# Attention in 64-row products on both row halves: one combined query-key matrix, a constant one in place of channel 0, probabilities that weight tokens, and logits kept without a DMA

## The chip, the cores and the metric

One core of a Trainium2 chip runs the whole program. The metric is the device time of one execution in microseconds. TensorE multiplies and writes PSUM (8 banks of 128 partitions x 512 fp32), VectorE, ScalarE and GpSimd do elementwise work, SyncE issues most DMAs. In the rows PE is TensorE (PEld its weight loads), DVE VectorE, ACT ScalarE, POOL GpSimd, SP SyncE. L749 is line 749 of the kernel before.

## The reference

Eight images of 32x32 pixels with 64 channels go through a deformable convolution, one attention head and a mixture of experts. What matters here is the attention and the router's logits:

```python
x = x + deform_conv(group_norm(x))                 # 8 x 1024 tokens x 64
t = to_tokens(x);  n = layernorm(t)                # over the 64 channels, no gain, no bias
q, k, v = n @ Wq + bq, n @ Wk + bk, n @ Wv + bv    # 64 wide
s = (q @ k.T) / 8, masked causally                 # 1024 x 1024 per image
t = t + softmax(s) @ v
n2 = layernorm(t);  logits = n2 @ gate_w.T + gate_b    # 32 experts
# per expert: softmax over the tokens, the 8 largest, expert MLP on their weighted sum, scattered back
```

A layer-normed token sums to zero over its channels, so its channel 0 is minus the sum of the others. That is why a one may take its place: with W[c] - W[0] as weights for c > 0 and the bias as row 0, the product is the same.

## The kernel before

Every engine runs a program written out by hand. The main loop has ten turns, b = 0 to 9, of 36 steps each. Turn b convolves image b, starts the attention of image b-1 and ends the attention of image b-2; `pe_turn`, `act_turn`, `dve_turn` and `pool_turn` put their pieces at numbered steps, each engine executes strictly in that order, and semaphores tie the engines together. There are no queues that reorder anything.

The convolution in a turn is 8 pieces: SyncE loads `stage` (3 in flight), ACT makes column weights (L554, L557), DVE multiplies them into `wring` (L708, three per piece), PE mixes image rows (`mix_rows`, L844, 12 products of 64 rows onto 32 columns each, alternately from partitions 0-63 and 64-127, into PSUM banks 0 and 1), ACT copies them to `zring` (L564), and PE accumulates them (`conv_pair`, L877, 96 rows onto 64 columns). Beside it the next image's offsets are made: PE L267 and L274, ACT L287, DVE L295, ACT L306 and L309 (each 128x1280).

The attention of one image, in order of steps:
- step 8: PE transposes `ln` (L788), ACT copies it as two 64x512 pieces to `channels`, which holds 64 channels and a row of ones (L589, twice)
- step 11: PE makes queries and keys at once (L803, 65 rows x 128 columns, 2 x 512 tokens), then the values (L808, 8 products); ACT copies q (L601) and v (L604), DVE copies k (L669), 64x1024
- steps 13, 15, 18, 26, 29, 32, 35, 39: `pe_score`, query block t = 0 to 7 of 128 queries against (t+1) x 128 keys: L749 with 64 rows, `qT` as weights, and a bf16 product that adds the mask (L752). DVE takes the negated maximum (L673), ACT the exponential with its row sum (L613), PE transposes the probabilities (L762), ACT copies them to `pT` (L583). A block waits for the exponential of the block before (`ex`), but the last image alternates two pairs of banks
- steps 21, 32, 39, 46: `pe_values`, L774, v weighted by `pT`; then ACT copies the sum `oT` (L626), PE transposes it (L832, step 11 of the next turn), DVE divides (L678, L682) and adds to the tokens (L685)
- then the second layernorm, its transposes and copy (L788, L589), the logits (L826, 65 rows onto 32 columns, 2 x 512), ACT L622 to `channels`, and SyncE's DMA L512 to `logits`; `pe_score` of the next image waits at t = 3 for L622

An fp32 product stands in the trace as two matmul instructions, a transpose or a bf16 product as one. After turn 9 `unless_near` reads a flag (a slow path for large offsets isn't taken), and `route`, `mlp` and `combine` finish; `route` begins when every engine has left the block, SyncE after the last logits have landed (`s["lg_ok"]`).

## Time and profile before

| | |
|---|---|
| median of 3 runs | 641.45 us (637.41 to 652.61) |
| profiled execution | 635.87 us |
| its span, first to last instruction | 634.0 us |
| mean granted TensorE clock | 0.88 |
| DVE, ACT, POOL busy | 49%, 47%, 23% of the span |
| turns with convolution | until about 492 us |
| last image's attention alone | about 503 to 568 us |
| route, MLP, combine | from 581.17 us |

The span is cut below by the start of a row, in microseconds from the first instruction. Busy PE counts a matmul from its start to its modelled end, so products that run side by side count once; the distance between the starts of two rows says what a piece costs.

### The profile page before, as it was taken

The page shows a single profiled execution, that of the slowest core. Times are in us where ns is not written, and L with a number is a line of the kernel's source. Part 1 is how long each engine was busy: PE and PEld are TensorE (multiplying, and loading weights), DVE is VectorE, ACT ScalarE, POOL GpSimd, SP SyncE. Part 2 cuts the span into 40 slices and gives each one's busy share as a digit, 9 for nine tenths or more (in the row PEclk, how much of TensorE's full clock was granted, in tenths as well). Part 3 has the DMA queues.
Part 4 walks back from the last instruction along what each step waited for, and adds up shares of the span by engine and source line. Part 5 has one row for each costly group of instructions (what it writes and reads, how often), then busy time and mean ns, then how long its engine had stood idle before and what let it go on. Part 6 is the DMA issues. An engine that isn't in the chain of part 4 may idle for free. (4 is left out here: it accounts for less than half of the span.)

```text
span 634.0 us, 13534 instructions
## 1 busy us (share of the span) xinstructions
PE 522.0 (82%) x5665; PEld 345.4 (54%) x5665; DVE 310.8 (49%) x444; ACT 296.6 (47%) x544; POOL 146.1 (23%) x121
## 2 busy tenths in 40 slices
PE   2508797999899989997999999999989799934594
PEld 1205564666556655674666566656665554422464
DVE  2125565575646566646666565535472541112124
ACT  1215444665466557565656655456554423312210
POOL 4200052033304341414331333300340330031000
PEclk9999877999979999999999999779999855585569
DMA  9389896684547356755773674645600000003706
GB/s 216 81 184 219 188 232 158 143 193 97 135 114 182 91 137 158 160 131 124 163 155 80 169 167 100 135 113 138 149 5 9 2 1 0 8 2 78 229 3 132
DMA packets 32282, 75.79 MB, mean 120 GB/s; under 512 B 21718, under 2 KB 23639, under 8 KB 25879
## 3 DMA queue, kind: packets, MB, share of 16 engines
q1 hardware_dynamic: 27336, 72.85, 49.8%
q10 hardware_dynamic: 4880, 2.01, 1.3%
q8 instruction: 47, 0.77, 0.5%
q14 instruction: 19, 0.16, 0.1%
HBM read 64.69 MB, written 7.01 MB: 113 GB/s over the span
## 5 line engine op out<-in xcount | busy, mean ns | idle before, releaser
L708 DVE TENSOR_TENSOR wring<-stage 96x640 f32<-96x640 f32 x192 | 160.8, 866 | 113.7 <-ACT stage L557 103.0
L877 PE MATMUL psum<-wring,zring 96*64 96x160 f32 (+4 forms) x1728 | 146.6, 305 | 18.4 <-DVE wring L708 18.3
L877 PEld LDWEIGHTS psum<-wring,zring 96*64 96x64 f32 x1728 | 114.7, 147 | 45.8 <-issue 43.3
L749 PE MATMUL psum<-kT,qT 64*128 64x512 f32 (+2 forms) x192 | 89.3, 576 | 15.4 <-ACT prob L613 8.4
L583 ACT ACTIVATE pT<-psum 128x512 f32<-128x512 f32 (+2 forms) x96 | 46.7, 487 | 93.0 <-PE psum L762 92.6
L564 ACT ACTIVATE zring<-psum 96x768 f32<-96x768 f32 x64 | 51.5, 805 | 75.2 <-PE psum L844 75.2
L673 DVE TENSOR_REDUCE negmax<-psum 128x1 f32<-128x128 f32 (+3 forms) x64 | 48.4, 757 | 75.0 <-PE psum L752 74.6
L844 PE MATMUL psum<-kern,img 64*32 64x192 f32 x1536 | 63.0, 363 | 7.9 <-ACT img L213 3.7
L749 PEld LDWEIGHTS psum<-kT,qT 64*128 64x128 f32 x192 | 34.4, 207 | 46.5 <-issue 34.1
L762 PE MATMUL psum<-const,prob 128*128 128x128 f32 x288 | 52.5, 295 | 6.0 <-ACT pT L583 6.0
L613 ACT ACTIVATE prob<-psum,negmax 128x128 f32<-128x128 f32 (+3 forms) x64 | 47.0, 734 | 5.9 <-DVE negmax L673 4.9
L554 ACT ACTIVATE stage<-stage,const 96x384 f32<-96x384 f32 x64 | 38.7, 604 | 19.1 <-DMA stage<-near 19.1
L774 PE MATMUL psum<-pT,v 128*64 128x128 f32 x576 | 46.6, 297 | 1.2 <-ACT pT L583 1.2
L844 PEld LDWEIGHTS psum<-kern,img 64*32 64x32 f32 x1536 | 30.9, 115 | 27.3 <-issue 11.8
L252 POOL TENSOR_SCALAR gs<-gs 64x1 f32<-64x1 f32 x8 | 8.6, 1077 | 160.9 <-DVE gs L244 160.9
L774 PEld LDWEIGHTS psum<-pT,v 128*64 128x64 f32 x576 | 38.3, 148 | 8.3 <-issue 6.5
L762 PEld LDWEIGHTS psum<-const,prob 128*128 128x128 f32 x288 | 32.8, 149 | 17.4 <-issue 15.7
L1235 POOL TENSOR_TENSOR norm_tmp<-tok,rn_small 128x512 f32<-128x512 f32 x8 | 8.3, 1041 | 142.6 <-DVE rn_small L1216 142.6
L557 ACT ACTIVATE stage<-stage 96x384 f32<-96x384 f32 x64 | 33.1, 517 | 0.8
L256 POOL TENSOR_SCALAR img<-img,gs 64x1024 f32<-64x1024 f32 x8 | 30.3, 3783 | 0.9
L788 PE MATMUL psum<-const,ln 128*128 128x128 f32 x64 | 12.6, 332 | 19.7 <-POOL ln L1245 13.7
L1235 POOL TENSOR_TENSOR norm_tmp<-tok,an_small 128x512 f32<-128x512 f32 x8 | 8.3, 1040 | 85.1 <-DVE an_small L1216 53.7
(116 smaller groups left out, 579.6 us busy)
## 6 DMA issues: line engine op xcount, KB each, us to landing
stage<-near SPq DMA_DIRECT2D x192, 288.0 KB, 4.9
w<-in_w SPq DMA_DIRECT2D x1, 2080.0 KB
tok<-in_x SPq DMA_DIRECT2D x8, 256.0 KB, 5.7
img<-img SPq DMA_DIRECT2D x8, 256.0 KB, 3.1
images<-img SPq DMA_DIRECT2D x8, 256.0 KB, 3.7
w<-in_w SPq DMA_DIRECT2D x1, 2048.0 KB
near<-tents SPq DMA_DIRECT2D x32, 45.0 KB
shifts<-offT SPq DMA_DIRECT2D x8, 128.0 KB, 5.1
```

Of the source, the lines that this page charges most:

```text
L554: act.activation(dx, dx, ACT.Abs, bias=cst("negx")[0:KX, 0:1]).then_inc(f["abs"], 1)
L557: act.activation(dx, dx, ACT.Relu, bias=1.0, scale=-1.0).then_inc(f["tx"], 1)
L564: act.activation(zring[0:KX, q % ZRING].rearrange("p (s e) f -> p e s f", e=2), psum[0:KX, 0:2, 0:2 * K * C].rearrange("p e (s f) -> p e s ...
L583: act.activation(pT[:, t % DEEP, j * P:(j + nb) * P], psum[:, prob_bank(n, a), 0:nb * P], ACT.Copy).then_inc(s["pe"], 1)
L613: act.activation(prob[:, t % 2, 0:(t + 1) * P], wide(t, a)[:, 0:(t + 1) * P], ACT.Exp, bias=negmax[:, t:t + 1], accum_out=rsum[:, 0, t:t + ...
L673: dve.tensor_reduce(negmax[:, t:t + 1], wide(t, a)[:, 0:(t + 1) * P], AX.X, ALU.max, negate=True).then_inc(s["mx"], 1)
L708: dve.tensor_tensor(rows[:, ky, :, place], stage[0:KX, q % STG, ky, 1:, :], stage[0:KX, q % STG, ky, 0, :].unsqueeze(1).to_broadcast([KX, ...
L749: pe.matmul(psum[:, score_bank(t, a) + h, 0:n], qT[:, t * P:(t + 1) * P], kT[:, h * HB:h * HB + n], start=True, stop=(h < t // 4))
L762: ins = pe.transpose(psum[:, prob_bank(n, a), m * P:(m + 1) * P], prob[:, t % 2, (j + m) * P:(j + m + 1) * P], ident)
L774: ins = pe.matmul(psum[C * h:C * h + C, 7, t // 2 * P:(t // 2 + 1) * P], v[:, j, :], pT[:, (t + h) % DEEP, j * P:(j + 1) * P], start=(j == ...
L844: ins = pe.matmul(psum[W * kx:W * kx + W, e, n * K * C:(n + 1) * K * C], img[C * e:C * e + C, b % 2, row, :], kern[C * e:C * e + C, kx, :] ...
L877: ins = pe.matmul(psum[C * e:C * e + C, 2 + half, (lo % 16) * W:(lo % 16 + n) * W], zring[0:KX, q % ZRING, i % 2 * 2 + e, ky * C:(ky + 1) ...
```

## The change

- The layernorm writes `u` (two images deep), channels 1 to 63; channel 0 is a one, set at the start. `ln2` is written directly (POOL's copy L538 is gone). Transposed, `keys` holds the even token blocks on partitions 0-63 and the odd ones on 64-127, in one 128x512 copy.
- At the start DVE subtracts W[0] from the weights, PE multiplies query and key weights into one matrix, ACT scales it into `wA` (twice, for both row halves), and PE waits for that ahead of turn 0.
- `asked` = `wA` x `keys`: two products of 64 rows, one on each row half, into two banks, copied by ACT and DVE, 128x512 each. The keys are `keys` itself.
- A score block is two products, even key blocks on rows 0-63 into one bank, odd ones on rows 64-127 into the next. For even t the second bank gets one block more, filled by a bf16 product of large negative numbers. Maximum and exponential read both banks, (t // 2 + 1) x 128 columns of each.
- No values are made: `pT` weights `u`. Its one gives the sum of the probabilities, so the exponential has no row sum. In place of the 4 transposes L832 there are 4 fp32 products of 130 columns with the value weights; DVE takes the reciprocal from their result.
- The logits are two products on both row halves, and ACT writes them to their place with the bias; DMA L512 and its waits are gone. In the slow path the loops are written out.

```diff
-        wqk = sb("wqk", [C + 1, 2 * C])
-        wv = sb("wv", [C + 1, C])
-        gate = sb("gate", [C + 1, E])
+        wrow = sb("wrow", [P, 2, WCOLS])
+        gate = sb("gate", [P, E + 1])
...
-        ln = sb("ln", [P, NT, C])
-        channels = sb("channels", [P, T])
-        lnT = channels[0:C + 1, :]
-        now = slice(P - E, P)
-        qT = sb("qT", [C, T])
-        kT = sb("kT", [C, T])
-        v = sb("v", [P, NT, C])
+        u = sb("u", [P, 2, NT, C])
+        keys = sb("keys", [P, HB])
+        keys2 = sb("keys2", [P, HB])
+        wA = sb("wA", [P, P])
+        asked = sb("asked", [P, 2, HB])
...
-            return psum[:, score_bank(t, a):score_bank(t, a) + 2, :].rearrange("p a q -> p (a q)")
+            n = (t // 2 + 1) * P
+            return psum[:, score_bank(t, a):score_bank(t, a) + 2, 0:n]
+
+        def column(j):
+
+            return (j % 2) * HB + j // 2 * P
...
-        def keep_channels(act, done):
-            blocks = lnT[0:C, :].rearrange("c (q h p) -> c q h p", h=2, p=P)
-            for h in range(2):
-                ins = act.activation(blocks[:, :, h, :], psum[C * h:C * h + C, 4, :].rearrange("c (q p) -> c q p", p=P),
-                                     ACT.Copy)
-            ins.then_inc(done, 1)
+        def keep_channels(act, kept, done):
+            act.activation(kept[:, :], psum[:, 4, :], ACT.Copy).then_inc(done, 1)
...
-                keep_channels(act, s["lnT"])
+                keep_channels(act, keys, s["lnT"])
             if n == AT_QKV + 1:
                 act.wait_ge(s["qk"], ONE + a + 1)
-                act.activation(qT[:, :], wide(0, a)[0:C, :], ACT.Copy, scale=scale).then_inc(s["q_sb"], 1)
-                act.wait_ge(s["v_mm"], ONE + a + 1)
-                act.wait_ge(s["pv"], ONE + a * (NT // 2))
-                act.activation(v.rearrange("p t f -> p (t f)"), psum[:, 6, :], ACT.Copy).then_inc(s["v_sb"], 1)
+                act.activation(asked[:, 0, :], psum[:, 4, :], ACT.Copy).then_inc(s["q_sb"], 1)
...
-                if t == 0:
-                    act.wait_ge(s["rs"], ONE + a)
-
-                act.activation(prob[:, t % 2, 0:(t + 1) * P], wide(t, a)[:, 0:(t + 1) * P], ACT.Exp,
-                               bias=negmax[:, t:t + 1], accum_out=rsum[:, 0, t:t + 1]).then_inc(s["ex"], 1)
+                act.activation(prob[:, t % 2, :].rearrange("p (h n) -> p h n", h=2)[:, :, 0:(t // 2 + 1) * P], wide(t, a),
+                               ACT.Exp, bias=negmax[:, t:t + 1]).then_inc(s["ex"], 1)
...
-                act.wait_ge(s["lg_ok"], ONE + 16 * a)
-                act.activation(channels[now, :], wide(0, a)[now, :], ACT.Copy).then_inc(s["lg_sb"], 1)
+                act.activation(logits[group][rows, :].rearrange("e (q h p) -> e h q p", h=2, p=P),
+                               psum[rows, 4:6, :].rearrange("e h (q p) -> e h q p", p=P), ACT.Identity,
+                               bias=gate[rows, E:E + 1]).then_inc(s["lg_sb"], 1)
...
-                dve.tensor_copy(kT[:, :], psum[C:P, 4:6, :].rearrange("c a q -> c (a q)")).then_inc(s["k_sb"], 1)
+                dve.tensor_copy(asked[:, 1, :], psum[:, 5, :]).then_inc(s["k_sb"], 1)
...
+                dve.reciprocal(share, weighted[:, :, :, C]).then_inc(s["rs"], 1)
...
-            for h in range(t // 4 + 1):
-                n = min(HB, (t + 1) * P - h * HB)
-                pe.matmul(psum[:, score_bank(t, a) + h, 0:n], qT[:, t * P:(t + 1) * P], kT[:, h * HB:h * HB + n],
-                          start=True, stop=(h < t // 4))
-
-            pe.matmul(wide(t, a)[:, t * P:(t + 1) * P], exact[:, 0, :], exact[:, 1, :], start=False, stop=True).then_inc(s["sc"], 1)
+            bank, i, odd = score_bank(t, a), t // 2, t % 2
+            query = slice(i * P, (i + 1) * P)
+            for h in range(2):
+                n = (i + 1 - (h > odd)) * P
+                if n:
+                    pe.matmul(psum[:, bank + h, 0:n], asked[C * h:C * h + C, odd, query],
+                              keys[C * h:C * h + C, 0:n], start=True, stop=(h != odd), skip_group_check=True)
+            if not odd:
+
+                pe.matmul(psum[:, bank + 1, query], exact[:, 0, :], exact[:, 2, :], start=(t == 0), stop=True,
+                          skip_group_check=True)
+            pe.matmul(psum[:, bank + odd, query], exact[:, 0, :], exact[:, 1, :], start=False, stop=True,
+                      skip_group_check=True).then_inc(s["sc"], 1)
...
-                    ins = pe.matmul(psum[:, 4 + h, :], wqk[:, :], lnT[:, h * HB:(h + 1) * HB],
+                    ins = pe.matmul(psum[:, 4 + h, :], wA[C * h:C * h + C, :], keys[C * h:C * h + C, :],
                                     start=True, stop=True)
                 ins.then_inc(s["qk"], 1)
-                pe.wait_ge(s["pe"], ONE + a * NCK)
-                for t in range(NT):
-                    ins = pe.matmul(psum[:, 6, t * C:(t + 1) * C], lnT[:, t * P:(t + 1) * P], wv[:, :],
-                                    start=True, stop=True)
-                ins.then_inc(s["v_mm"], 1)
...
-                    ins = pe.matmul(psum[now, 4 + h, :], gate[:, :], lnT[:, h * HB:(h + 1) * HB],
-                                    start=True, stop=True)
+                    ins = pe.matmul(psum[logit_place(a)[1], 4 + h, :], gate[C * h:C * h + C, 0:E],
+                                    keys2[C * h:C * h + C, :], start=True, stop=True)
                 ins.then_inc(s["lg"], 1)
             if n == AT_OUT:
                 pe.wait_ge(s["oT"], ONE + a + 1)
+                pe.wait_ge(s["pe"], ONE + (a + 1) * NCK)
                 for q in range(4):
-                    ins = pe.transpose(psum[:, 7, q * P:(q + 1) * P], oT[:, q * P:(q + 1) * P], ident)
+                    ins = pe.matmul(psum[:, 6 + q // 2, q % 2 * 2 * VW:(q % 2 + 1) * 2 * VW], oT[:, q * P:(q + 1) * P],
+                                    wrow[:, 0, WV:], start=True, stop=True)
...
-                        keep_logits(sync, b - 3)
...
+                act.wait_ge(s_amm, 1)
+                act.activation(wA[:, :], psum[:, 4, 0:P], ACT.Copy, scale=scale).then_inc(s_asb, 1)
...
+                dve.tensor_tensor(wrow[:, 0, :], wrow[:, 0, :], wrow[:, 1, :], ALU.subtract).then_inc(s_less, 1)
...
+                pe.wait_ge(s_less, 1)
+                pe.matmul(psum[:, 4, 0:P], wrow[0:C, 0, WQ:WQ + P], wrow[0:C, 0, WK:WK + P],
+                          start=True, stop=True).then_inc(s_amm, 1)
+                pe.wait_ge(s_asb, 1)
```

How the order moves. First PE (TensorE), between the end of image a-1's attention and the first score block of image a, step 46 of the one and steps 8 to 13 of the other. Before:

```order
L774 MATMUL psum<-pT,v 64x128 x15
L877 MATMUL psum<-wring,zring 64x160 x6
L832 MATMUL psum<-const,oT 128x128 x4
L803 MATMUL psum<-channels,wqk 128x512 x2
L808 MATMUL psum<-wv,channels 128x64 x8
L877 MATMUL psum<-wring,zring 64x160
L877 MATMUL psum<-wring,zring 64x128
L877 MATMUL psum<-wring,zring 64x32
L877 MATMUL psum<-wring,zring 64x160 x4
L749 MATMUL psum<-kT,qT 128x128
L752 MATMUL psum<-exact 128x128
```

And with the change:

```order
L774 MATMUL psum<-pT,u 64x128 x15
L874 MATMUL psum<-wring,zring 64x160 x6
L828 MATMUL psum<-wrow,oT 128x130 x4
L803 MATMUL psum<-keys,wA 128x512 x2
L874 MATMUL psum<-wring,zring 64x160
L874 MATMUL psum<-wring,zring 64x128
L874 MATMUL psum<-wring,zring 64x32
L874 MATMUL psum<-wring,zring 64x160 x4
L745 MATMUL psum<-keys,asked 128x128
L749 MATMUL psum<-exact 128x128
L751 MATMUL psum<-exact 128x128
```

The eight value products between queries and convolution are gone, the transposes have become products, and one bf16 product is added.

DVE (VectorE) at the same place. Before:

```order
L708 TENSOR_TENSOR wring<-stage 96x5x128 x2
L678 RECIPROCAL rsum<-rsum 128x8
L708 TENSOR_TENSOR wring<-stage 96x5x128
L682 TENSOR_TENSOR att<-psum,rsum 128x512
L685 TENSOR_TENSOR tok<-tok,att 128x512
L669 COPY kT<-psum 64x1024
```

And with the change:

```order
L701 TENSOR_TENSOR wring<-stage 96x5x128 x3
L673 RECIPROCAL rsum<-psum 128x8
L675 TENSOR_TENSOR att<-psum,rsum 128x512
L678 TENSOR_TENSOR tok<-tok,att 128x512
L663 COPY asked<-psum 128x512
```

The reciprocal now stands behind the last `wring` product of the piece and behind PE's result, directly in front of the division.

PE at score block t = 4 of a turn. Before:

```order
L749 MATMUL psum<-kT,qT 128x512
L749 MATMUL psum<-kT,qT 128x128
L752 MATMUL psum<-exact 128x128
L762 MATMUL psum<-const,prob 128x128 x4
L234 MATMUL psum<-mv,const 64x2
```

And with the change:

```order
L745 MATMUL psum<-keys,asked 128x384
L745 MATMUL psum<-keys,asked 128x256
L749 MATMUL psum<-exact 128x128
L751 MATMUL psum<-exact 128x128
L762 MATMUL psum<-const,prob 128x128 x4
```

The 640 columns are the same; now 384 of them stand on one row half and 256 on the other.

## Rows read from the trace of the kernel before

**Rows 1.** The page, busy time by engine.
```profile
PE 522.0 (82%) x5665; PEld 345.4 (54%) x5665; DVE 310.8 (49%) x444; ACT 296.6 (47%) x544; POOL 146.1 (23%) x121
```

**Rows 2.** Windows: stretch, length, busy of five engines, granted clock, DMA share, GB/s.
```profile
286.70:345.20 58.50, 54.25 (x656) 36.19 (x656) 36.15 (x52) 35.52 (x66) 18.28 (x14) 1.00 0.61 140
...
503.00:554.10 51.10, 46.68 (x157) 26.02 (x159) 11.30 (x17) 15.49 (x33) 6.39 (x7) 0.50 0.01 3
...
403.90:421.00 17.10, 16.94 (x146) 11.12 (x152) 9.25 (x14) 7.34 (x17) 6.30 (x6) 0.50 0.46 105
```

**Rows 3.** Timeline of PE, score blocks t = 3 and 7: start, us, work.
```profile
302.91 1.12 PE L749 MATMUL psum<-kT,qT 64*128 64x512 f32 x2
303.96 0.23 PE L752 MATMUL psum<-exact 128*128 128x128 bf16 x1
304.03 0.50 PE L762 MATMUL psum<-const,prob 128*128 128x128 f32 x3
...
322.56 1.98 PE L749 MATMUL psum<-kT,qT 64*128 64x512 f32 x4
```

**Rows 4.** Timeline of PE, the row mixing and what follows it.
```profile
335.50 0.87 PE L844 MATMUL psum<-kern,img 64*32 64x192 f32 x24
...
336.29 1.75 PE L774 MATMUL psum<-pT,v 128*64 128x128 f32 x28
```

**Rows 5.** Timeline of all engines, end of one attention to first score block.
```profile
338.30 0.60 ACT L626 ACTIVATE oT<-psum 128x512 f32<-128x512 f32 x1 [1.02 <-PE psum L774]
...
339.01 0.65 PE L832 MATMUL psum<-const,oT 128*128 128x128 f32 x4
...
339.50 1.88 PE L803 MATMUL psum<-channels,wqk 65*128 65x512 f32 x4
...
341.22 1.89 PE L808 MATMUL psum<-wv,channels 65*128 65x64 f32 x16
...
341.69 0.82 DVE L708 TENSOR_TENSOR wring<-stage 96x640 f32<-96x640 f32 x1 [3.81 <-ACT stage L557]
...
343.04 1.10 PE L877 MATMUL psum<-wring,zring 96*64 96x160 f32 x14
...
343.87 1.23 DVE L669 COPY kT<-psum 64x1024 f32<-64x1024 f32 x1
...
345.24 0.46 PE L749 MATMUL psum<-kT,qT 64*128 64x128 f32 x2 [1.10 <-DVE kT L669]
```

**Rows 6.** Groups by form: busy us, mean ns, idle before.
```profile
L1430 DVE COPY hT<-psum 128x512 f32<-128x512 f32 x4 | 2.8, 691 | 21.6 <-PE psum L1398 21.6
L678 DVE RECIPROCAL rsum<-rsum 128x8 f32<-128x8 f32 x8 | 1.5, 193 | 1.4 <-ACT prob L613 1.4
```

**Rows 7.** Timeline of ACT, the copy of the logits.
```profile
301.56 1.02 ACT L622 ACTIVATE channels<-psum 32x1024 f32<-32x1024 f32 x1
```

**Rows 8.** Timeline, last image: values, logits, their DMA, start of `route`.
```profile
513.67 3.51 PE L808 MATMUL psum<-wv,channels 65*128 65x64 f32 x16
...
571.95 3.62 PE L826 MATMUL psum<-channels,gate 65*32 65x512 f32 x4 [1.28 <-ACT channels L589]
...
576.66 0.51 SPq L512 DMA_DIRECT2D logits<-channels  x1
...
581.22 1.22 DVE L1261 TENSOR_REDUCE r_nmx<-logits 128x1 f32<-128x1024 f32 x1 [15.03 <-PEq L1092]
```

**Rows 9.** Timeline, first product of turn 0 and ACT's last column weights ahead of it.
```profile
48.15 1.55 PE L877 MATMUL psum<-wring,zring 96*64 96x128 f32 x12 [16.26 <-DVE wring L708]
...
49.17 0.52 ACT L557 ACTIVATE stage<-stage 96x384 f32<-96x384 f32 x1
```

**Rows 10.** Timeline of PE, block t = 0 of images 3 and 5, block 3 of image 5.
```profile
286.74 0.46 PE L749 MATMUL psum<-kT,qT 64*128 64x128 f32 x2 [1.10 <-DVE kT L669]
...
403.79 0.64 PE L749 MATMUL psum<-kT,qT 64*128 64x128 f32 x2 [1.10 <-DVE kT L669]
...
424.93 1.09 PE L749 MATMUL psum<-kT,qT 64*128 64x512 f32 x2 [0.35 <-ACT channels L622]
```

More of the change, by code:

```diff
@@ L39 @@
 REACH = 5
+WQ, WK, WV = 0, P, 2 * P
+VW = C + 1
+WCOLS = WV + 2 * VW
 def constants():
@@ L962, in pool_again @@
             pool.wait_ge(s["g_d"], ONE + K * B)
-            with pool.Fori(B, 2 * B) as a:
+            for a in range(B, 2 * B):
                 pool_norm(pool, a, ONE + a)
@@ L1033, in dve_again @@
             dve.sem_inc(s["x1"], B)
-            with dve.Fori(B, 2 * B) as a:
+            for a in range(B, 2 * B):
                 for n in range(STEPS):
@@ L1078, in pe_again @@
             pe.wait_ge(s["g_x1"], ONE + B)
-            with pe.Fori(B, 2 * B) as a:
+            for a in range(B, 2 * B):
                 for n in range(STEPS):
```

126 lines of the change are left out of this document (66 added, 60 removed).

## The prediction

> **What bounds the kernel now.** I read the page's busy times first: PE is busy 82% of the span and no other engine half of it [rows 1]. [...] Last I read one turn in order of time, because an engine that is 93% busy may still stand in a chain where its own work is cover. It does at one place: the first score block began 1.10 us late because DVE's copy of the keys was late, although the value products had run in front of it [rows 5]. So PE time is worth its full price from block 3 on, and little between step 11 and block 0.
>
> **Score blocks.** Block 3 streams 512 columns and takes 303.96 - 302.91 = 1.05 us; block 7 streams 1024, and its run is 1.98 against 1.12 us, 0.86 more [rows 3]. That is 1.68 ns a column and a fixed 0.19 us a block. With the change a block costs what its longer half streams, 128 x (t // 2 + 1) columns, if the halves run side by side. Do they? Nothing here shows 64 rows onto 128 columns, but L844 alternates row halves and banks in the same way onto 32: 24 instructions of 192 columns at 0.84 ns are 3.9 us one by one, 1.3 us if only the three column groups overlapped, and took 336.29 - 335.50 = 0.79 [rows 4]. So the row halves overlap, and I take it for 128 columns too. Bounds: nothing saved, or half of all columns. Blocks 3 to 7 are shorter by 256, 256, 384, 384 and 512 columns, 1792 x 1.68 ns = 3.0 us, less 0.07 us for each of two more bf16 products (304.03 - 303.96) [rows 3]: 2.9 us an image. Their waits for exponentials are covered by convolution, and I take off 1 us over all for block 7 of image 6, which nothing soon waits for. Images 0 to 6: 19 us. Blocks 0 to 2 stand in front of waits already, and the maximum and exponential of even blocks get 128 columns more while the row-sum reads go: nothing either way.
>
> [...]
>
> **Queries, keys, values.** On PE this part loses a lot: L808 343.04 - 341.22 = 1.82 us, and half of L803's 341.22 - 339.50 = 1.72. Against it the 4 transposes (0.49 us) become 8 instructions; priced like L808's, 1.82/16 = 0.11 each, they are 0.91, so +0.4 [rows 5]. Net 2.3 us less PE work. But what stands behind it waits for another chain: `oT` copied from 338.30, ACT's zring, tents and column weights, DVE's `wring` at 341.69, division, addition, key copy until 345.10, PE at 345.24 [rows 5]: 6.94 us. In it only the last copy shrinks, from 1.23 us to 0.69 (128x512 out of PSUM), and the reciprocal, which stood ahead, joins with 0.19 plus a hand-over, 0.25 [rows 6]. So block 0 comes 0.3 us earlier, not 2.3, and PE's wait grows from 1.1 to about 1.1 + 2.3 - 0.3 = 3.1 us, in two parts, since L877 at step 13 needs that same `wring`, which ends at 342.5 [rows 5]. Bounds 0 and 2.3 us an image; the rows decide for 0.3. Six images: 1.7 us. Image 0 has no such chain before it; I take 2 us.
>
> **Logits.** L826 has L803's form of four 512-column instructions and halves, 0.86 us. Block 3 waits for ACT's L622, which began at 301.56, ended at 302.58, and PE was at block 3 at 302.91 [rows 7, 3]. ACT was busy with stage pieces ahead of it, so only this 0.3 us is sure. Bounds 0.3 and 0.86; five images at 0.3 and one without convolution beside it at 0.8: 2 us. ACT's saved copies (one `channels` copy in each stage, v, half of q) and POOL's lie beside PE; I count them nowhere but at the end.
>
> **The last image**, at half clock. Values 3.5 us go, and half of the queries and keys, which have the form of L826 and like it take 3.4 us without the tail [rows 8]: 5.2 in all. The products for `oT` add 0.9, and since DVE's division and copy take their place as the thing waited for I leave 1 us: 3.3. Score blocks: all eight are shorter by 2048 columns, at twice 1.68 ns 6.9 us, less four bf16 products at 0.1: 6.5. Image 6's logits 1.7. With half as much PE work the exponentials will show at some blocks: -1. Together 10.5 us.
>
> **The end.** The last logits: one copy less, 0.6; product 3.6 to 1.9, 1.7; then from the DMA's issue to the first `route` work 581.22 - 576.66 = 4.56 us [rows 8], of which the barrier, about 0.5, remains, so 4.0; reciprocal and products of 130 columns give 0.6 back. 5.7 us.
>
> **The start.** PE now waits ahead of turn 0 for `wA`, which ACT makes behind its third pair of column weights, ended 49.69. That is about 0.3 us later 50.0, where PE began at 48.15 [rows 9]: 1.9 us lost, since PE then works without a pause up to the offsets that everything after waits for. Bounds 0 and 1.9; I take 1.9. The subtraction on DVE and 350 KB more weights fall into DVE's and PE's first idle time.
>
> **Sum.** 19 + 1.7 + 2 + 2 + 10.5 + 5.7 - 1.9 = 39 us from the span of 634.0, so 595; with the 1.9 us around it the profiled time of 635.9 becomes 597. The median shown is 0.9% above that execution, so I predict 601.
>
> **Rivals.**
> *The waits follow (0.12).* ACT and DVE, at 36 of 58 us, take up in every turn what PE gives. For it: the wait at block 0, and waits on exponentials. Against: from block 3 on PE hardly waits. If only a third of the 19 us passes, the time is 601 + 13 = 614.
> *The halves don't run side by side, or the change doesn't do what it says (0.08).* Then the blocks, logits and query products save nothing and 32 bf16 products add 2 us; left are 3.7 for the chain, the values of the last image, the DMA and the copy, less the start: about 6 us, time 635, within 2%. Against it: rows 4.
> *The clock falls more often (0.09).* After the 1.10 us wait of image 5 the clock was 0.50 from 403.9 to 421.0 [rows 2], and blocks 0 to 3 took 21.1 us where image 3 took 16.2 [rows 10]: 5.0 us lost on 17.1, 0.29 us per us at half clock. The same wait of image 3 left the clock at 1.00. The new wait is 3.1 us. An extra 50 us at half clock over the turns would cost 15, time 616. [...]
> *The same, and slower (0.04).* It decides from 39/0.29 = 135 us more of half clock, some 20 us in each of seven turns: all but the densest part. For that no fall may be caught again before the next score blocks, as one was at 421.0; at 250 us more the time is 634 - 39 + 73, near 675.
> *The clock rises in the last image (0.06).* For it: PE does the same work closer together. Against it: 46.7 busy of 51.1 us didn't lift it before [rows 2]. At full clock half of what is left of its streaming goes too, another 12 us: 589.
>
> **Chances.** Likeliest case 0.61, 601 with its own range 590 to 612. A measurement here tells about 2% from no change. Faster by more: 0.61 + 0.12 + 0.09 + 0.06 = 0.88; same 0.08; slower 0.04. The range 586 to 624 takes in the first two rivals on the faster side whole and leaves out the last tails.
>
> **What would show it.** Right: block 7 takes about 1.05 us, block 3 about 0.63, products on the two halves starting within 0.05 us of each other; the row of block 0 shows a wait for DVE's `asked` near 1.4 us with another ahead of L877 on `wring`; turns of about 55 us; `route` within 1 us of ACT's last logits row. Wrong: block 7 near 1.9; a granted clock well under 0.88 over the turns; new waits for exponentials ahead of blocks 4 to 7.

## The result and the profile after

The changed kernel takes 600.8 us (median of 10 runs, 590.97 to 610.52) where the kernel before, run beside it, takes 644.4 (637.41 to 658.45): ratio 0.928, 95% interval 0.921 to 0.935. Medians are those of all runs, while each ratio and its interval compare only the faster runs of both kernels (those within 1.5% of the fastest of their kernel). The profiled execution took 600.93 us, its span is 599.1 against 634.0, 34.9 us less. Stretches of the clock and distances between rows are read from this one execution of each kernel; over all runs of the changed kernel the mean granted clock lies between 0.82 and 0.89, so the pattern of its falls is not the same in each. First the page's busy times, answering to [rows 1]:

```profile
PE 476.0 (79%) x5651; PEld 325.2 (54%) x5651; DVE 306.2 (51%) x446; ACT 278.5 (46%) x457; POOL 141.5 (24%) x113
```

PE lost 46 us of busy time and still leads; the span lost 35. The distances between score blocks 0 say where, with the forecast's terms sorted to the same stretches:

| stretch (to block 0 of image ...) | before | after | less | forecast |
|---|---|---|---|---|
| start to 0 | 111.9 | 111.4 | 0.5 | 0.1 |
| 0 to 6, six turns | 352.0 | 334.1 | 17.9 | 20.6 |
| 6 to 7 | 53.3 | 50.7 | 2.6 | 5.7 |
| 7 to route | 64.1 | 50.5 | 13.6 | 12.9 |
| route to the end | 52.8 | 52.4 | 0.4 | 0 |

Windows of the changed kernel (columns as in [rows 2]): one turn, the longest stretch at half clock in a turn, and two stretches of the last image:

```profile
279.30:334.20 54.90, 49.72 (x654) 34.13 (x655) 35.23 (x52) 33.25 (x55) 18.18 (x13) 0.97 0.62 147
...
389.20:406.30 17.10, 16.93 (x158) 11.75 (x164) 9.48 (x14) 6.69 (x13) 5.48 (x5) 0.50 0.44 107
...
498.40:515.50 17.10, 13.75 (x61) 7.27 (x60) 5.36 (x7) 6.14 (x11) 4.46 (x4) 0.50 0.01 1
515.50:532.50 17.00, 10.99 (x97) 7.12 (x93) 4.90 (x7) 7.24 (x11) 0.00 (x0) 1.00 0.00 1
```

A turn takes 54.9 instead of 58.5 us. The last image, at 0.50 from 502.9 to 554.1 us before, rose to the full clock at 515.5. Score blocks 3 (of image 4) and 7 (of image 3), timeline of PE, against [rows 3]:

```profile
350.06 0.70 PE L745 MATMUL psum<-keys,asked 64*128 64x256 f32 x4 [1.41 <-ACT logits L614]
350.70 0.23 PE L751 MATMUL psum<-exact 128*128 128x128 bf16 x1
```

```profile
312.80 1.13 PE L745 MATMUL psum<-keys,asked 64*128 64x512 f32 x4
313.86 0.23 PE L751 MATMUL psum<-exact 128*128 128x128 bf16 x1
```

350.70 - 350.06 = 0.64 and 313.86 - 312.80 = 1.06 us, as forecast (0.63 and 1.05); the two halves of block 7 start 7 ns apart. Block 3 now waits 1.41 us for ACT's logits. The chain to block 0 of image 4, all engines, against [rows 5]:

```profile
327.68 0.60 ACT L620 ACTIVATE oT<-psum 128x512 f32<-128x512 f32 x1 [1.01 <-PE psum L774]
...
328.39 1.16 PE L828 MATMUL psum<-wrow,oT 128*128 128x130 f32 x8
...
329.48 1.13 PE L803 MATMUL psum<-keys,wA 64*128 64x512 f32 x4
...
330.54 1.10 PE L874 MATMUL psum<-wring,zring 96*64 96x160 f32 x14
330.94 0.58 ACT L599 ACTIVATE asked<-psum 128x512 f32<-128x512 f32 x1
331.07 0.82 DVE L701 TENSOR_TENSOR wring<-stage 96x640 f32<-96x640 f32 x1 [3.92 <-ACT stage L560]
331.81 0.20 DVE L673 RECIPROCAL rsum<-psum 128x8 f32<-128x8 f32 x1
332.05 0.69 DVE L675 TENSOR_TENSOR att<-psum,rsum 128x512 f32<-128x512 f32 x1
...
333.38 0.68 DVE L663 COPY asked<-psum 128x512 f32<-128x512 f32 x1
...
334.21 0.46 PE L745 MATMUL psum<-keys,asked 64*128 64x128 f32 x2 [2.57 <-DVE asked L663]
```

From the start of ACT's copy `oT` to block 0 pass 334.21 - 327.68 = 6.53 us, 6.94 before: 0.41 less, although 2 us of PE work are gone. The rest stands in the wait, now 2.57 us. L874 ahead of it did not wait. After this wait the clock fell to 0.50 in each of the seven turns, for 10, 10, 3.4, 3.4, 3.4, 17 and 13.7 us; before, in three. In the changed kernel these stretches start within 2 us behind block 0, but for the first of the three of 3.4 us: it started at 228.8, 5.9 us behind block 0 of image 2. Block 0 of image 0, which has no such chain ahead, waits too: 2.23 us for DVE's copy, where the kernel before had no wait.

### The profile page after: what moved, and what is told of

The parts are those of the page before. It is cut to its first block and busy times, and to the rows that moved or that the text cites. A ratio compares the mean times of both kernels' runs of the same rounds, so it can differ in the third digit from the quotient of the medians.

```text
span 599.1 us, 13359 instructions
## 1 busy us (share of the span) xinstructions
PE 476.0 (79%) x5651; PEld 325.2 (54%) x5651; DVE 306.2 (51%) x446; ACT 278.5 (46%) x457; POOL 141.5 (24%) x113
## 5 line engine op out<-in xcount | busy, mean ns | idle before, releaser
L701 DVE TENSOR_TENSOR wring<-stage 96x640 f32<-96x640 f32 x192 | 156.9, 846 | 113.3 <-ACT stage L560 106.8
L874 PE MATMUL psum<-wring,zring 96*64 96x160 f32 (+4 forms) x1728 | 154.1, 317 | 19.4 <-ACT wA L1147 17.3
L874 PEld LDWEIGHTS psum<-wring,zring 96*64 96x64 f32 x1728 | 121.6, 156 | 52.5 <-issue 32.7
L745 PE MATMUL psum<-keys,asked 64*128 64x128 f32 (+3 forms) x240 | 57.8, 520 | 27.6 <-DVE asked L663 17.5
L667 DVE TENSOR_REDUCE negmax<-psum 128x1 f32<-128x256 f32 (+3 forms) x64 | 52.6, 821 | 50.1 <-PE psum L751 49.6
L762 PE MATMUL psum<-const,prob 128*128 128x128 f32 x288 | 52.4, 294 | 8.6 <-ACT pT L586 6.2
L605 ACT ACTIVATE prob<-psum,negmax 128x256 f32<-128x256 f32 (+3 forms) x64 | 50.5, 788 | 9.7 <-DVE negmax L667 9.3
L774 PE MATMUL psum<-pT,u 128*64 128x128 f32 x576 | 46.0, 294 | 1.2 <-ACT pT L586 1.2
L745 PEld LDWEIGHTS psum<-keys,asked 64*128 64x128 f32 x240 | 22.1, 211 | 42.2 <-issue 34.2
L774 PEld LDWEIGHTS psum<-pT,u 128*64 128x64 f32 x576 | 37.7, 146 | 8.1 <-issue 6.3
L297 DVE TENSOR_TENSOR tents<-offT,const 128x1536 f32<-128x1536 f32 x8 | 14.1, 1759 | 26.0 <-ACT offT L289 26.0
L1235 POOL TENSOR_TENSOR norm_tmp<-tok,an_small 128x512 f32<-128x512 f32 x8 | 8.3, 1042 | 79.9 <-DVE an_small L1216 54.3
```

What stands on the lines that cost most here:

```text
L605: act.activation(prob[:, t % 2, :].rearrange("p (h n) -> p h n", h=2)[:, :, 0:(t // 2 + 1) * P], wide(t, a), ACT.Exp, bias=negmax[:, t:t + ...
L667: dve.tensor_reduce(negmax[:, t:t + 1], wide(t, a), AX.XY, ALU.max, negate=True).then_inc(s["mx"], 1)
L701: dve.tensor_tensor(rows[:, ky, :, place], stage[0:KX, q % STG, ky, 1:, :], stage[0:KX, q % STG, ky, 0, :].unsqueeze(1).to_broadcast([KX, ...
L745: pe.matmul(psum[:, bank + h, 0:n], asked[C * h:C * h + C, odd, query], keys[C * h:C * h + C, 0:n], start=True, stop=(h != odd), skip_grou ...
L762: ins = pe.transpose(psum[:, prob_bank(n, a), m * P:(m + 1) * P], prob[:, t % 2, column(j + m):column(j + m) + P], ident)
L774: ins = pe.matmul(psum[C * h:C * h + C, 7, t // 2 * P:(t // 2 + 1) * P], u[:, a % 2, j, :], pT[:, (t + h) % DEEP, j * P:(j + 1) * P], star ...
```

## The experiments

Three questions: is it the overlap of the row halves that shortened the turns; what does the wait at block 0 cost, as a wait and through the clock; and why did the start and the end give other sums than forecast. "Block 0 to block 0" is again the distance of two starts.

**Both halves on one row half.**

```diff
-                pe.matmul(psum[:, bank + h, 0:n], asked[C * h:C * h + C, odd, query],
-                              keys[C * h:C * h + C, 0:n], ...
+                pe.matmul(psum[:, bank + h, 0:n], asked[0:C, odd, query],
+                              keys[0:C, 0:n], ...
```

> The changed kernel with both products of every score block on rows 0 to 63 (the odd key blocks are scored with the even blocks' keys and queries, so the probabilities are others; nothing else differs). Theory (the overlap of the two row halves is what shortened the blocks, and behind block 3 a shorter block passes in full): block 7 of image 3 goes from 1.05 us back to about 1.9, block 3 from 0.64 to about 1.05, the turn of that image from 54.9 to about 57.9, and the time rises by 19 us in the turns and up to 6.5 in the last image, to 622 to 627. Rival (the waits follow, most of the 35 us came from the removed pieces): the blocks lengthen, but ACT and DVE were the pace, so the turn stays within 1 us of 54.9 and the time rises by less than 8 us.

632.2 us, ratio to before 0.981 (0.969 to 0.992). Window of one turn, at full clock, and block 7 in it (timeline of PE):

```profile
229.30:287.40 58.10, 51.66 (x654) 35.47 (x654) 36.91 (x52) 33.24 (x55) 17.07 (x13) 1.00 0.58 139
```

```profile
265.19 1.98 PE L745 MATMUL psum<-keys,asked 64*128 64x512 f32 x4
267.10 0.23 PE L751 MATMUL psum<-exact 128*128 128x128 bf16 x1
```

Same instructions, 1.91 us in place of 1.06 and a turn of 58.1 in place of 54.9: 3.2 us a turn is what the overlap is worth, and it passes whole (block 7 alone lost 0.85). ACT and DVE, at 33 and 37 of 58 us, were not the pace. The ratio to the kernel before says that the two are within 3% of each other: without the overlap most of the gain is gone. The time rose by 31 us, more than the 25 expected. Three of the six turns took 60.8 to 63.7 us, with the clock at half for 51 us in the six; as the changed kernel has 48 us there, this doesn't account for all of it, and the rest stays open.

**The copy that block 0 waits for, first.**

```diff
-            if n == AT_QKV + 2:
+            if n == AT_QKV + 1:
                 dve.wait_ge(s["qk"], ONE + a + 1)
                 dve.tensor_copy(asked[:, 1, :], psum[:, 5, :])
```

> The changed kernel with one edit: DVE copies its half of the combined product (asked, L663) at step 12, ahead of the next piece's first weights, the reciprocal, division and addition, which it followed. Theory (block 0 comes late only because of what stands ahead of that copy): the wait of block 0 falls from 2.57 us to under 1, block 0 of image 4 starts about 1.9 us earlier behind the end of the convolution products; block 0's maximum then waits for division and addition in its place, so of the 1.9 us about 1.2 remain, 1.2 us a turn from block 0 of one image to that of the next, 8 us over seven turns, or a few us more if the clock then falls in fewer than seven turns. Rival (the chain merely moves on: the maximum and the probabilities wait behind the division): turns stay at 54.9 within 0.3 us, time unchanged.

603.1 us, ratio 0.938 (0.931 to 0.945): no gain. Block 0 did come early, 3.94 us behind `oT` (329.73 to 333.67) instead of 6.53. But the turns from images 1 to 4 got longer. Windows of the turn from there on and of its stretch at half clock, then PE's waits (us in total, times, longest):

```profile
333.70:391.70 58.00, 52.05 (x655) 35.42 (x655) 35.75 (x52) 33.56 (x55) 17.71 (x13) 0.91 0.59 137
341.20:351.40 10.20, 9.60 (x82) 6.37 (x90) 5.53 (x7) 4.32 (x8) 3.14 (x2) 0.50 0.65 147
```

```profile
PE psum L745 <- ACT prob L605: 21.7, 20, 2.0
```

The wait came back in pieces: blocks 1 and 2 wait for exponentials (1.94 and 1.25 us), and on DVE block 0's maximum (337.13) stands behind division (334.28) and addition (335.00). And the clock was at half for 10.2 us in each turn from image 1 on, instead of 3.4 in the middle ones. The first turn, at full clock, took 48.7 us: its end comes early and its start, without a chain ahead of it, doesn't. Neither theory had the clock; the next runs take the two apart.

**Products in the wait.** A tile `zero` is set at the start; bank 2 holds the convolution's sum, to which zeros may be added.

```diff
+            if t == 0 and not alone(a):
+                for _ in range(8):
+                    pe.matmul(psum[:, 2, 0:P], ident, zero[:, :], start=False, stop=True, ...)
             if t == 0:
                 pe.wait_ge(s["q_sb"], ONE + a + 1)
```

> The changed kernel with eight fp32 products of 128 columns that add zeros, in front of block 0 of images 0 to 6, where PE stands 2.57 us; they cost about 8 x 0.215 = 1.7 us at full clock and lie within the wait. Theory (the pause sends the clock down, at 0.29 us per us of half clock): the granted clock stays at 1.00 behind block 0 in most turns, against stretches of 10, 10, 3.4, 3.4, 3.4, 17 and 13.7 us at 0.50 in the changed kernel; 61 us x 0.29 = up to 18 us less by that price, but 3.4 us stretches lie where PE waits anyway, so I expect 6 to 15 us less. Rival (the stretches at half clock lie where PE waits for DVE and ACT and cost nothing): the clock stays up and the time doesn't change. Third: eight products are not enough and the clock falls as before.

587.0 us (582.82 to 591.22), ratio 0.914 (0.904 to 0.924). That is 14 us below the changed kernel by the medians; the two intervals overlap a little, the single times (from 590.97 there) almost not at all, and the traces say where the time went. Windows of a middle turn and of the one to block 0 of image 6, then block 0 of image 4:

```profile
273.40:328.30 54.90, 50.21 (x671) 34.89 (x671) 35.23 (x52) 33.25 (x55) 18.19 (x13) 1.00 0.63 147
383.24:434.87 51.63, 46.52 (x615) 32.89 (x616) 31.88 (x47) 29.76 (x51) 11.84 (x10) 1.00 0.60 139
```

```profile
328.30 0.46 PE L749 MATMUL psum<-keys,asked 64*128 64x128 f32 x2 [0.60 <-DVE asked L664]
```

The eight products began at 325.65 and took 2.05 us, where 1.7 were estimated (128 columns at the 1.68 ns of [rows 3], eight times). Of the 2.57 us wait 0.60 were left; at image 6, where the wait had been 1.55, nothing was left. The clock stayed at 1.00 from 99.7 to 468.4 us: in the changed kernel it had fallen near all seven of these blocks 0, each with a wait of 1.55 to 2.58 us, and with the waits filled it fell at none. The turns from images 3 and 4 stayed at 54.9: their 3.4 us at half clock, directly behind block 0, had cost nothing. The same 3.4 us begun 5.9 us behind block 0 of image 2 had cost something: that turn went from 56.4 to 54.9. The turn to image 6 went from 56.3 to 51.6, the one to image 7 from 50.7 to 45.1, the first from 54.3 to 51.2. From block 0 of image 0 to that of image 7 it is 367.8 us instead of 384.8: 16.9 us, for 58 us less at half clock (71.7 less the two free stretches, 6.8 left), 0.29 us per us.

**The same in the kernel before**, five products in its 1.10 us wait:

```diff
+            if t == 0 and not alone(a):
+                for _ in range(5):
+                    pe.matmul(psum[:, 2, 0:P], ident, zero[:, :], start=False, stop=True, ...)
```

> The kernel before with five fp32 products of 128 columns that add zeros, in front of block 0 of images 0 to 6, in its 1.10 us wait; nothing else. Theory (the kernel before lost to the clock too, but less, and the change itself gives about what its terms say at equal clock): the half-clock stretches from 171.8, 345.9 and 403.9 us, 30.7 us, vanish; at 0.27 us per us, and nothing for the one of 3.4 us, that is 7 us less, near 636 against 643 of the same session; against the 587 of the changed kernel with its fill this leaves 49 us at equal clock. Rival (the fall is no matter of this wait): the clock falls in some turns as before and the time is unchanged.

629.8 us (625.22 to 635.15), ratio 0.988 (0.974 to 1.003). By the medians 13 us less, but the interval touches 1. Its span is 623.4, 10.6 less. The five products took 1.38 us from 282.98 on, and block 0 follows them at 284.29 without a wait. Window of a middle turn:

```profile
225.80:284.30 58.50, 55.51 (x668) 37.40 (x667) 36.14 (x52) 35.41 (x66) 18.28 (x14) 1.00 0.60 140
```

58.5 against 54.9, both at 1.00: the change is worth 3.6 us in a middle turn with the clock left out (forecast 2.9 for the blocks, 0.3 and 0.3). The two filled kernels are 629.8 - 587.0 = 43 us apart, as are the unfilled ones; the 49 expected assumed that the clock had cost the kernel before less.

The clock wasn't held everywhere. One turn took 61.3 us, with 3.4 us at half behind block 2 and 3.4 ahead of the next block 0. Windows of the 12.4 us ahead of that second fall and of the fall:

```profile
387.80:400.20 12.40, 12.40 (x161) 8.93 (x160) 6.33 (x8) 8.28 (x12) 0.60 (x1) 1.00 0.41 98
400.20:403.60 3.40, 3.40 (x22) 2.96 (x22) 3.30 (x6) 0.60 (x1) 0.00 (x0) 0.50 0.41 106
```

PE was busy all of the 12.4 us, and the clock fell all the same. So a pause is not the only thing that a fall follows, and what else does is open.

**Copy first, and filled** (two, eight and five such products ahead of blocks 0, 1 and 2):

> The changed kernel with DVE's copy of asked first, and products that add zeros in front of block 0 (two), block 1 (eight) and block 2 (five) of images 0 to 6. Theory (the first run of the early copy was slower only because the wait came back in pieces at blocks 1 and 2 and the clock stayed at half for 10.2 us in each turn, 10.2 x 0.29 = 3.0 us, just the difference between turns of 58.0 and 54.9): with the clock at 1.00 turns take 53 to 54 us, about 1 us less than the 54.9 of the other filled kernel, time about 580. Rival (the waits in front of blocks 1 and 2 themselves eat the gain): turns of 54.9 or more, time 587 or above.

587.9 us, ratio 0.922 (0.910 to 0.934). Window of the turn from block 0 of image 4:

```profile
327.10:381.70 54.60, 51.39 (x685) 36.41 (x684) 35.24 (x51) 33.35 (x55) 18.30 (x13) 1.00 0.62 146
```

The time is the rival's, the turns are 0.3 us below the rival's 54.9: at full clock the early copy gives 0.3 us a turn here, not 1. The products put in are not wholly free in this run: block 0 starts 4.5 us behind `oT` instead of 3.9, and block 1 0.65 us behind the end of the exponential that it needs. So here is what the copy gives without them. Block 2 starts 11.90 us behind `oT` with the early copy alone (341.63 - 329.73) and 12.32 in the first filled kernel (334.08 - 321.76), both at full clock but for the last 0.4 us of the first:

```profile
341.63 1.22 PE L745 MATMUL psum<-keys,asked 64*128 64x256 f32 x4 [1.25 <-ACT prob L605]
```

```profile
334.08 0.70 PE L749 MATMUL psum<-keys,asked 64*128 64x256 f32 x4 [0.69 <-ACT prob L606]
```

Of the 2.6 us by which block 0 came early 0.4 are left at block 2. So of the 58.0 us 3.4 were the clock's (0.33 us per us). That the rest is held by the chain from `oT` over division and addition to block 0's maximum fits these rows, but no run shortened that chain.

**No value products in the kernel before.** They are replaced by four bf16 products, so what attention weights is wrong.

```diff
-                for t in range(NT):
-                    ins = pe.matmul(psum[:, 6, t * C:(t + 1) * C], lnT[:, t * P:(t + 1) * P], wv[:, :], ...)
+                for t in range(4):
+                    ins = pe.matmul(psum[:, 6, t * P:(t + 1) * P], exact[:, 0, :], exact[:, 1, :], ...)
```

> The kernel before with its eight value products replaced by four bf16 products of 128 columns (0.07 us each), so the values that attention weights are wrong; queries, keys and everything behind stay. Theory (on PE the value products only cover the wait for DVE's key copy): PE's wait at block 0 grows from 1.10 us by about 1.5, images 0 to 6 gain nothing, image 7 at half clock gains up to 2.9 us, and the clock falls in more turns than before, so the time changes by -3 to +6 us. Rival (PE time is worth its price there too): 7 x 1.5 + 2.9 = 13 us less.

640.5 us, ratio 1.002 (0.996 to 1.008). Timeline of PE, block 0 of image 3:

```profile
289.85 0.46 PE L749 MATMUL psum<-kT,qT 64*128 64x128 f32 x2 [2.61 <-DVE kT L669]
```

The wait grew from 1.10 to 2.61, by all that was removed; from `oT` (282.91) to block 0 pass 6.94 us, to the hundredth as before. The clock then fell near block 0 of every image from 1 on, and the turns from images 1 to 4 took 61.0 to 62.1 us where one had taken 62.1 and three 58.5; the one from image 5, with less at half clock than before, took 57.4 instead of 60.1. On PE this part of the change is worth nothing in a turn, as forecast.

**The logits' DMA alone**, removed from the kernel before: ACT writes to `logits[group][rows, :]`, products go to `logit_place(a)`, L512 and its waits are gone, and the slow path is written out as in the change.

> The kernel before with one part of the change: ACT writes the logits to their place and the DMA and its waits are gone. Forecast term: from ACT's last logits row to route's first work 0.5 us remains of 4.6, 4.0 less. Rival, after the changed kernel (2.7 us between the two rows there): the block's end has its own cost that the DMA's landing only partly covered, 1.9 us less. To be read from the two rows, not from the medians.

644.4 us, ratio 1.017 (1.009 to 1.024). Whether it is slower is unclear: by the medians it is 644.4 (10 runs) against 642.9 (19 runs of the kernel before, beside it). No gain shows either. In its profile two turns took 63.6 and 64.3 us, with the clock at half for about 19 us in each. Timeline, the last logits and route's first work:

```profile
585.99 1.02 ACT L621 ACTIVATE logits<-psum 32x1024 f32<-32x1024 f32 x1 [3.71 <-PE psum L825]
590.74 1.22 DVE L1254 TENSOR_REDUCE r_nmx<-logits 128x1 f32<-128x1024 f32 x1 [14.17 <-PEq L1088]
```

From the copy's end to `route`: 590.74 - 587.01 = 3.7 us, before 581.22 - 576.64 = 4.6. The same stretch of the changed kernel:

```profile
540.93 1.92 PE L821 MATMUL psum<-keys,gate 64*32 64x512 f32 x4 [0.69 <-ACT keys L590]
542.89 1.11 ACT L614 ACTIVATE logits<-psum,gate 32x1024 f32<-32x1024 f32 x1 [2.02 <-PE psum L821]
...
546.70 1.22 DVE L1261 TENSOR_REDUCE r_nmx<-logits 128x1 f32<-128x1024 f32 x1 [10.94 <-PEq L1086]
```

2.7 us. So the stretch lost 0.9 and 1.9 us, not 4.0. What took the place of the DMA? The trace has a record of each engine's arrival at the barrier in front of `route`. In the run with the logits alone PE's comes at 586.90, 0.95 us behind its last product; ACT's is the last, at 590.37, 3.3 us behind its branch over the slow path, which is now written out. In the kernel before ACT's came 0.46 us behind its branch. With 0.46 here too, `route` would have begun about 0.9 us behind the copy: 3.6 us less, near the forecast (an estimate from these records).

**A shorter slow path**, `range(B, B + 1)` in place of `range(B, 2 * B)` in its four loops, which aren't executed:

> The changed kernel with the written-out loops of the slow path (which isn't taken) over one image instead of eight, on all four engines; what is executed is the same. It is about the end term: between ACT's branch over the slow path (0.7 us behind its last logits row) and its arrival at the barrier 2.6 us pass in the changed kernel, 3.3 in the run with the logits alone and 0.5 in the kernel before, whose slow path is short. Theory (ACT pays for the length of the code that it branches over): the 2.6 us shrink to about 0.5, route starts 0.6 us behind the logits instead of 2.7, and the DMA's removal shows its forecast 4.0. Rival (the gap is another's, for instance a wait of the engine for its pipeline): it stays at 2.6.

598.7 us, ratio 0.928 (0.921 to 0.935), not to be told from the changed kernel. The same stretch again:

```profile
540.91 1.11 ACT L614 ACTIVATE logits<-psum,gate 32x1024 f32<-32x1024 f32 x1 [2.02 <-PE psum L821]
...
544.20 1.22 DVE L1261 TENSOR_REDUCE r_nmx<-logits 128x1 f32<-128x1024 f32 x1 [10.42 <-PEq L1086]
```

2.2 us, 0.5 less. ACT's part of the theory held: its record at the barrier follows its branch after 0.46 us, as before the change, in place of 2.6. But PE's came 3.0 us behind its last product (2.8 in the changed kernel, 0.75 before the change) and now was the last, 1.7 us behind ACT's. The trace has PE's branch itself: it begins 1.0 us behind the start of the last logits products and lasts 3.31 us in the kernel before, 3.68 in the changed one, 3.82 here, and 3.75 in a later run where these products take 1.05 us instead of 1.92. So in these four PE arrives 4.4 to 5.0 us behind the start of the logits products, however short they are; in the kernel before 3.6 us of this lay beside the products. Halving them did not bring PE to the barrier sooner. Why the branch lasts so long stays open; it didn't get shorter with the slow path.

**The copy of `wA` ahead of the column weights.**

```diff
+                act.wait_ge(s_amm, 1)
+                act.activation(wA[:, :], psum[:, 4, 0:P], ACT.Copy, scale=scale).then_inc(s_asb, 1)
                 for q in range(3):
                     column_tents(act, q, 0)
                     column_tents(act, q, 1)
-                act.wait_ge(s_amm, 1)
-                act.activation(wA[:, :], psum[:, 4, 0:P], ACT.Copy, scale=scale).then_inc(s_asb, 1)
```

> The changed kernel with ACT's copy of wA moved ahead of the three pairs of column weights at the start. Theory (PE's first product of turn 0 stands for that copy alone): it starts at about 48.1 us as before the change instead of 49.6, and everything behind it is 1.5 us earlier: 1.5 us less, below what the medians resolve, to be read from the trace. Rival: the copy in its new place waits for PE's product and holds up the column weights, and turn 0 starts later by as much as it waits.

601.2 us, ratio 0.932 (0.922 to 0.943), unchanged. First convolution product of turn 0 and first transposes of image 0, of the changed kernel and then of this one:

```profile
49.61 1.55 PE L874 MATMUL psum<-wring,zring 96*64 96x128 f32 x12 [17.25 <-ACT wA L1147]
...
103.72 0.63 PE L788 MATMUL psum<-const,u 128*128 128x128 f32 x4 [0.40 <-POOL u L1245]
```

```profile
48.05 1.55 PE L874 MATMUL psum<-wring,zring 96*64 96x128 f32 x12 [15.49 <-DVE wring L701]
...
102.82 0.63 PE L788 MATMUL psum<-const,u 128*128 128x128 f32 x4 [3.44 <-POOL u L1245]
```

The start is 1.56 us earlier, but PE then waits 3.44 us for the first layernorm; block 0 of image 0 comes at 111.25 instead of 111.40.

**Fill in the last image** (with the first fill and the early `wA`), `spin(pe, k)` being k products of `ident` with itself into bank 2, unused by then:

> The filled kernel (eight products that add zeros ahead of block 0 of images 0 to 6) with the early copy of wA and with 45 more idle products of 128 columns in the pauses of the last image: six ahead of its transposes, three ahead of the products for oT, four each ahead of blocks 0 and 6, two to four ahead of the probabilities of each block, five ahead of image 6's transposes. Theory (the half clock from 482.0 to 499.1 in the filled kernel costs what it costs elsewhere): the clock stays at 1.00 until the attention ends, 17 us x 0.27 = 4.6 us less, near 582 against 587. Rival (in the last image ACT and DVE set the pace, and PE at half clock is no loss): clock up, last image as long as before, 29.6 us from block 0 to the last value products, or longer by the products put in.

584.4 us, ratio 0.908 (0.902 to 0.914). The clock stayed at 1.00 from 173 to 514 us, and from block 0 of image 7 to the copy of `oT` 28.3 us passed (479.59 to 507.88) against 31.7 in the changed and the first filled kernel:

```profile
507.88 0.60 ACT L621 ACTIVATE oT<-psum 128x512 f32<-128x512 f32 x1 [2.06 <-PE psum L786]
```

3.4 us for 17 us at half clock, 0.20 per us, so PE was still part of the pace.

**Fill in the last layernorm's wait** (with the first fill):

> The filled kernel with 38 idle products of 128 columns (38 x 0.215 = 8.2 us at full clock) in PE's 9.2 us wait for the last layernorm, ahead of the last image's second transposes. Theory (the clock is at half from 516.2 to 560.5 us there because of this pause): the last transposes and logits take 0.6 and 1.0 us instead of 1.1 and 1.9, 1.4 us less, and what route and the experts stream on PE goes faster too, 3 to 8 us less in all, near 581. Rival: route and MLP are paced by DVE, ACT and loads and the clock falls again in them: 1.4 us less at most.

585.2 us, ratio 0.909 (0.902 to 0.915). Timeline of PE, the last logits:

```profile
523.35 1.05 PE L830 MATMUL psum<-keys,gate 64*32 64x512 f32 x4 [0.69 <-ACT keys L591]
```

The logits' products took 1.05 instead of 1.92 us, the transposes 0.63 instead of 1.09, but `route` to the end took 53.4 us instead of the first filled kernel's 52.4, which takes back the 1.0 us won ahead of `route`: the rival holds. The 38 products took 8.65 us; the clock fell behind them all the same, at 525.9 instead of 516.2, and was at 0.50 until 560.0 (560.5 in the first filled kernel).

**All fill together.**

> All of the fill together: eight products that add zeros ahead of block 0 of images 0 to 6, the 45 idle products in the last image's pauses, the early copy of wA, and the 38 idle products in the wait for the last layernorm. Theory (the gains of the parts stand at different places and add up): the attention of the last image as in the run with fill there (28.3 us from block 0 to the copy of oT, 3.3 less than with the first fill alone), last transposes and logits 1.4 us shorter, span about 579 to 580, median 583. Rival: the clock falls elsewhere in exchange (as behind the tail fill, where route took 1.0 us more), and the time stays at 584 to 587 like each alone.

581.6 us (580.51 to 585.14, 6 runs), ratio 0.911 (0.905 to 0.917): with the parts' intervals not to be told from any filled kernel, but 3% below the changed one. In its profile block 0 of image 0 was 2.8 us later than with the fill in the last image (114.9; clock at half from 75.5 to 96.0 and from 102.8 to 113.0), and from block 0 of image 7 to the copy of `oT` it took 29.9 us, not 28.3, with 3.4 us at half clock: the rival's fall elsewhere did happen, and that the gains add up isn't shown.

## Why the prediction held, and where its steps missed

- **Score blocks, 19 us: right in mechanism and size.** 3.2 us a turn by taking the overlap away (2.9 forecast), 1.06 and 0.64 us for blocks 7 and 3. The overlap onto 128 columns was inferred from one onto 32; the run on one row half is what shows it. The prediction's 93% is PE's share of the first window of [rows 2].
- **The chain, 0.3 us per image: right.** 0.41 measured; and removing the value products alone gave nothing. The wait was forecast as "about 1.1 + 2.3 - 0.3 = 3.1 us, in two parts, since L877 at step 13 needs that same `wring`": 2.57 us, in one part. That `wring` belongs to a later piece: L874 started at 330.54 while L701 began at 331.07. The products for `oT` cost more, 329.48 - 328.39 = 1.09 us instead of 0.91; the combined product took 330.54 - 329.48 = 1.06 where I halved 1.72 to 0.86. So each of the two took 0.2 us more than its terms, and L821 at half clock, 1.92 against half of 3.62, 0.1 more. What these 0.2 us are, no run shows; here they lie inside or beside waits.
- **The clock.** The sum held nothing for it, which was wrong. The rival that it falls more often came true in its condition, though not in its size: behind all seven blocks 0, 47.8 us at half between blocks 0 of images 0 and 6 against 30.7. Without the stretches of 3.4 us that cost nothing (two, and one before) that is 13.7 us more, at 0.29 us per us 4.0 us; the price read from [rows 10] was right. At full clock the six turns differ by about 21 us (3.0 in the first, 3.4 to 3.8 in the others); less 4.0 that is 17, measured 17.9. Falls came near all seven blocks 0 with waits of 1.55 to 2.58 us, near three of the five with 1.10 us before, and near none in the first filled kernel; the fall at 400.2 us in the filled kernel before, behind 12.4 us of PE without a pause, is one that a wait doesn't explain.
- **The last image, 10.5 us.** The step that failed is that it stays "at half clock", that is, that the clock there is the same before and after. Ahead of block 0 of image 7 it was worse than forecast: 23.9 us at half clock from image 6's block 0 on instead of 14.2, and 2.6 us gained for 5.7 (9.7 us more, at 0.29 2.8 of the missing 3.1). Behind 515.5 the clock was up, the low rival's condition: from block 0 to the copy of `oT` it took 559.34 - 517.12 = 42.2 us before and 527.87 - 496.15 = 31.7 now, 10.5 less where the blocks, image 6's logits and the waits had 7.2. That covers what the end term lacked, 13.6 us in all for 12.9. The misses cancel by luck. The terms price a column at half clock at twice the 1.68 ns; measured are 3.51 us at 0.50 [rows 8] for the values that take 1.89 at 1.00 [rows 5], and 1.92 (changed kernel) against 1.05 (last layernorm's wait filled) for the last logits, 1.86 and 1.83 times.
- **The end, 5.7 us.** Mis-sized: "of which the barrier, about 0.5, remains, so 4.0". The 0.5 was an estimate that no run shows; 2.7 us remained, 0.36 of it between the last engine's arrival (546.34) and `route`, and 1.9 were gained. The term put the change's own written-out slow path at nothing (2.6 us behind ACT's branch) and didn't see PE's branch of over 3 us beside the logits products. And from `oT` to the last transposes 11.3 us pass instead of 10.2, 1.1 given back for the 0.6 forecast. Behind `oT` it is 3.1 us less in all, not 5.7.
- **The start, -1.9 us.** PE did start 1.5 us later, but "everything after waits for" the offsets was wrong: a wait for POOL's first layernorm absorbs it. The term is worth about 0 (0.15 us at block 0). The 2 us for image 0's block 0 were wrong too, "Image 0 has no such chain before it": it waits 2.23 us for DVE's copy, behind `wring` pieces that wait for ACT. The two terms were to give 0.1 together and gave 0.5, again two misses that cancel.
- **Logits.** Block 3 now waits 0.7 to 1.4 us for ACT, 6.5 us in seven waits: the halved product didn't pass in full, as the bounds said.

The sum missed the span by 4 us (595 for 599.1). That the forecast time, 601, met the measured 600.8 is luck: it put the median 0.9% above the profiled execution (597 x 1.009 is 602, not 601), and this time the profiled execution was as long as the median. Of the signs named, the rows of blocks 3 and 7 and the turns of 55 us came out; `route` within 1 us of ACT's logits (2.7) and a wait near 1.4 us at block 0 (2.57) did not.

## What to carry to other kernels

When a resource is freed inside a stretch that waits on another engine's chain, price the piece by the chain and not by the work removed (here 0.41 us for 2 us of PE work), then ask what the longer pause does to TensorE's clock (47.8 us at half over six turns, before 30.7). Two products that contract over 64 rows each are worth putting on both row halves: here, with a bank for each, block 7 took 1.06 us that way and 1.91 on one row half, at equal instructions. And where a short wait is followed by falls of the clock, idle products inside the wait are a cheap try: 14 us of 601 here by the medians, where reordering the chain gave nothing. They are free only as far as they end before what the wait is for arrives (with the early copy two of them put block 0 4.5 us behind `oT` instead of 3.9), and they don't hold the clock everywhere. Removing a DMA at the end of a block paid here 1.9 of 4.6 us, as ACT reached the barrier 2.6 us behind its branch and PE's branch took 3.68.

## What the runs showed that I had not expected

- Removing work left the time no better: without the value products the ratio is 1.002, with the clock at half in more turns; without the DMA the medians are 644.4 against 642.9, with longer stretches at half clock in the profile, although its rows at the end are 0.9 us shorter.
- A stretch of 3.4 us at half clock directly behind block 0 cost nothing (turns of 54.9 with and without it), one of 10.2 us later in the turn 3.4 us.
- The clock also fell when PE had been busy for all of the 12.4 us before (filled kernel before, 400.2 us).
- Moving the waited-for copy ahead split a wait of 2.57 us into 1.94 and 1.25, and the clock stayed down three times as long in the middle turns.
- At the block's end ACT reached the barrier 2.6 to 3.3 us behind its branch over a long slow path that isn't taken, against 0.46 over a short one. PE's own branch took 3.3 to 3.9 us in nearly all runs (4.9 in one), whatever the length.
